# Eight mask products of a mixture-of-experts layer: two expert pairs in one PSUM bank, low parts on VectorE over all rows

## The edit

- The chunk c of two neighbouring pairs goes to one bank: the first pair's product to rows 0 to 63, the second's to rows 64 to 127, each with the 64 columns of `mask_l` that are its own. There are four such banks' worth instead of eight, with as many matmuls as before; the hidden rows are computed behind the first of them instead of behind the second.
- ScalarE copies all 128 rows: to `mask_w` rounded, and to `mask_t` scaled by a column of 0 and 1 that is 1 in the rows of the third copy. There are three `mask_t` buffers instead of two.
- The low part moves from GpSimd to VectorE: `mask_w = mask_w * low_rows + mask_t` over all rows, with `low_rows` -1 in the third copy's rows and +1 elsewhere. That gives `mask_t - mask_w` in the third copy's rows and leaves the others as they are. It stands in four places of VectorE's order.
- `mask_w` is not cleared by GpSimd at the start any more, and ScalarE's copies stand at other places in its order.

```diff
-        mask_chunks = [(A["w_gu"][:, p, k, c * CHUNK:(c + 1) * CHUNK], 2 * p + c)
-                       for p in range(PAIRS) for c in range(2) for k in range(KH)]
+        mask_chunks = [(A["w_gu"][:, 2 * pp + odd, k, c * CHUNK:(c + 1) * CHUNK], 2 * (2 * pp + c) + odd)
+                       for pp in range(PAIRS // 2) for c in range(2) for odd in range(2) for k in range(KH)]
...
                 wait(pe, mask_done, n - 1)
-                p, c = divmod(n, 2)
+                pp, c = divmod(n, 2)
                 inside = [s for s in SEGMENTS if c * CHUNK <= s[0] < (c + 1) * CHUNK]
-                for k in range(KH):
-                    j = n * KH + k
-                    pe.wait_ge(mask_chunk_in[j % NMASK], 16 * (j // NMASK + 1))
-                    weights = mask_raw[j % NMASK]
-                    for at, width, e in inside:
-                        at -= c * CHUNK
-                        last = mm(bank_y[n % 2][:, at:at + width], mask_l[:, k, p // 2, e, :], weights[:, at:at + width],
-                                  (k, at) == (0, 0), k == KH - 1)
-                last.then_inc(mask_full, 1)
+                for odd in range(2):
+                    rows = slice(64 * odd, 64 * odd + 64)
+                    for k in range(KH):
+                        j = (n * 2 + odd) * KH + k
+                        pe.wait_ge(mask_chunk_in[j % NMASK], 16 * (j // NMASK + 1))
+                        weights = mask_raw[j % NMASK]
+                        for at, width, e in inside:
+                            at -= c * CHUNK
+                            last = mm(bank_y[n % 2][rows, at:at + width], mask_l[:, k, pp, e, rows], weights[:, at:at + width],
+                                      (k, at) == (0, 0), k == KH - 1)
+                    last.then_inc(mask_full, 1)
...
-            for n in range(2):
-                mask_mm(n)
+            mask_mm(0)
             hidden_rows()
-            for n in range(2, 2 * PAIRS):
+            for n in range(1, PAIRS):
                 mask_mm(n)
...
+            def mask_low(n):
+
+                pp, c = divmod(n, 2)
+                dst = mask_w[:, pp, c * CHUNK:(c + 1) * CHUNK]
+                dve.wait_ge(mask_done, n + 1)
+                stt(out=dst, in0=dst.bitcast(F32), scalar=low_rows[:, 0:1], in1=mask_t[n % 3], op0=ALU.mult, op1=ALU.add)\
+                    .then_inc(mask_ready, 1)
...
             squared(3)
+            mask_low(0)
             radius(2)
...
                 chunk_scale(n)
+            for n in (1, 2):
+                mask_low(n)
             x2_low()
             top_k_start()
             top_k_end()
             hidden(0, SW[0], 0, shared_bank(0, 1))
+            mask_low(3)
             soft_start()
...
-                p, c = divmod(n, 2)
-                o = 64 * (p % 2)
-                act.wait_ge(mask_full, n + 1)
-                if n == 0:
-                    act.wait_ge(mask_zero, 1)
-                wait(act, mask_ready, n - 1)
-                fn(mask_t[n % 2][o + 32:o + 48, :], bank_y[n % 2][o + 32:o + 48, 0:CHUNK], ACT.Copy)
-                fn(mask_w[o:o + 48, p // 2, c * CHUNK:(c + 1) * CHUNK], bank_y[n % 2][o:o + 48, 0:CHUNK], ACT.Copy)\
-                    .then_inc(mask_done, 1)
+                pp, c = divmod(n, 2)
+                act.wait_ge(mask_full, 2 * n + 2)
+                if n == 2:
+                    act.wait_ge(z_ready, SLABS)
+                if n == 3:
+                    act.wait_ge(mask_ready, 1)
+                fn(mask_t[n % 3], bank_y[n % 2][:, 0:CHUNK], ACT.Identity, scale=small[:, 7:8])
+                fn(mask_w[:, pp, c * CHUNK:(c + 1) * CHUNK], bank_y[n % 2][:, 0:CHUNK], ACT.Copy).then_inc(mask_done, 1)
...
-            for n in (0, 1):
-                mask_parts(n)
+            mask_parts(0)
             squares(2)
             square_sine()
-            mask_parts(2)
             set_of("natural_log_exp_and_others")
             modulus(2)
             squares(3)
-            mask_parts(3)
+            mask_parts(1)
             root_logarithm(2)
             modulus(3)
             inverse_root(2)
             root_logarithm(3)
-            for n in (4, 5):
-                mask_parts(n)
             inverse_root(3)
-            for n in (6, 7):
-                mask_parts(n)
+            mask_parts(2)
+            mask_parts(3)
             factor_copy(2)
...
-            masks_low(range(2 * PAIRS), re_ready, 3)
```

More of the change, by code:

```diff
@@ L136, in build @@
         b2 = [tile(acts, 20), tile(late, 27)]
-        mask_t = [tile(late, 15)[:, 0:CHUNK], late[:, 512 * 19 - CHUNK:512 * 19]]
+        mask_t = [tile(late, 15)[:, 0:CHUNK], late[:, 512 * 19 - CHUNK:512 * 19], tile(late, 26)[:, 0:CHUNK]]
         mask_raw = [tile(late, 20 + i)[:, 0:CHUNK] for i in range(NMASK)]
@@ L170, in build @@
             "half_decay", "full_decay", "two_decay", "less_decay", "half_turns", "tiny"))
-        half_pi, log_half, spare = sb("half_pi", [P, 1]), sb("log_half", [P, 1]), sb("spare", [P, 1])
+        half_pi, log_half, spare, low_rows = (sb(n, [P, 1]) for n in ("half_pi", "log_half", "spare", "low_rows"))
         inv_i, inv_f = sb("inv_i", [P, E], I32), sb("inv_f", [P, E])
@@ L208, in build @@
             "wg_full", "wg_ready", "bias_full", "bias_ready", "prep_e", "prep_l", "prep_done", "onehot_done")
-        chunk_hi, chunk_rest, chunk_scaled, mask_full, mask_ready, mask_done, mask_zero = named(
-            "chunk_hi", "chunk_rest", "chunk_scaled", "mask_full", "mask_ready", "mask_done", "mask_zero")
+        chunk_hi, chunk_rest, chunk_scaled, mask_full, mask_ready, mask_done = named(
+            "chunk_hi", "chunk_rest", "chunk_scaled", "mask_full", "mask_ready", "mask_done")
         var1, rs1_ready, xn_ready, xt_full, xt_ready, gx_full, ga_full, th_ready, tg_ready, sums_ready, step_turned = named(
@@ L487, in mask_mm @@
                 wait(pe, mask_done, n - 1)
-                p, c = divmod(n, 2)
+                pp, c = divmod(n, 2)
                 inside = [s for s in SEGMENTS if c * CHUNK <= s[0] < (c + 1) * CHUNK]
-                for k in range(KH):
-                    j = n * KH + k
-                    pe.wait_ge(mask_chunk_in[j % NMASK], 16 * (j // NMASK + 1))
-                    weights = mask_raw[j % NMASK]
-                    for at, width, e in inside:
-                        at -= c * CHUNK
-                        last = mm(bank_y[n % 2][:, at:at + width], mask_l[:, k, p // 2, e, :], weights[:, at:at + width],
-                                  (k, at) == (0, 0), k == KH - 1)
-                last.then_inc(mask_full, 1)
+                for odd in range(2):
[9 more added lines that the diff above has]
+                    last.then_inc(mask_full, 1)
             def out_bias():
-                pe.wait_ge(mask_done, 2 * PAIRS)
+                pe.wait_ge(mask_done, PAIRS)
                 for s in range(SUB):
@@ L650, in first_low_rank_mask @@
             def first_low_rank_mask():
-                pe.wait_ge(mask_ready, 2 * PAIRS)
+                pe.wait_ge(mask_ready, PAIRS)
                 low_rank_mask(0, 0)
@@ L1161, in _ @@
             ts(prep[:, 2:3], a_par[:, 0:1], 0.0, None, ALU.max)
+            ts(low_rows[:], small[:, 7:8], -2.0, 1.0, ALU.mult, ALU.add)
             link(ts(half_turns[:], a_par[:, 1:2], 1.0 / (4 * math.pi), None, ALU.mult))
@@ L1613, in chunk_low @@
                     tt(lo, raw_of(n), hi.bitcast(F32), ALU.subtract).then_inc(chunk_done[n % NRAW], 1)
[L1615 to L1627, removed]
             def hid_rest(N, m, j):
@@ L1643, in _ @@
             link(nc.gpsimd.memset(powers[:, 1, :], -0.5))
-            nc.gpsimd.memset(mask_w[:].bitcast(F32), 0.0).then_inc(mask_zero, 1)
             nc.gpsimd.memset(stack[:].bitcast(F32), 0.0).then_inc(stack_zero, 1)
@@ L1767, in lay_out @@
     small[:, 6] = np.arange(P) % E
+    small[:, 7] = np.arange(P) % 64 // 16 == 2
     d = {"w_gu": w_gu, "w_sgu": w_sgu, "w_router": rows(a["L0_ffn_gate_weight"].T),
```

## The computation

```python
def expert(muW, gW, gqa, gqb, gs, uW, uqa, uqb, us, dW, dqa, dqb, ds, w):
    xe = x + w @ muW.T                                   # w: 8 routing weights of a token
    gate = jax.nn.silu(_fused_linear(xe, gW, gqa, gqb, gs, w))
    up = _fused_linear(xe, uW, uqa, uqb, us, w)
    return _fused_linear(gate * up, dW, dqa, dqb, ds, w)
...
x = x + _layernorm(_L0_attn_ref(_layernorm(x, axis=-1), ...), axis=-1)   # a gated complex recurrence
x = x + _layernorm(_L0_ffn_ref(_layernorm(x, axis=-1), ...), axis=-1)    # 8 experts and a shared one
```

## Where the time went without the edit

| | |
|---|---|
| time, median of 2 runs | 272.92 us (271.64 to 274.2) |
| the profiled execution's own time | 271.66 us |
| span of its slowest core (8 cores: 265.0 to 269.9) | 269.9 us |
| TensorE busy | 228.9 us (85%) |
| VectorE busy | 154.4 us (57%) |
| ScalarE busy | 126.3 us (47%) |
| GpSimd busy | 106.9 us (40%), 11.1 of it the eight low parts of the masks (1,382 ns each) |
| chain that ended last | PE 55%, DVE 22%, POOL 8%, ACT 8%, issue 4%, DMA 3% |

### One profiled run, no edit

One profiled execution on the slowest core, in us unless ns is written; L12 is line 12 of the kernel. 1 busy time (PEld: TensorE's weight loads), 2 busy tenths in 40 slices (PEclk: granted clock), 3 DMA queues, 4 the chain that ended last, 5 costly groups with the idle time before them and its releaser, 6 DMA issues.

```text
span 269.9 us, 3380 instructions; the slowest of 8 cores (265.0 to 269.9 us)
## 1 busy us (share of the span) xinstructions
PE 228.9 (85%) x1194; PEld 163.6 (61%) x1194; DVE 154.4 (57%) x349; ACT 126.3 (47%) x210; POOL 106.9 (40%) x105
## 2 busy tenths in 40 slices
PE   8685027599999799969968999999999999999990
PEld 3442023269979799826354565768577756876780
DVE  1679968999165899796966931641153125213235
ACT  4057556814886841450049677353545154302200
POOL 6110022000171143032775739497295828510412
PEclk9999755979999755997999999999999999999996
DMA  5589300000043420250304203630143020000002
GB/s 126 176 246 272 137 0 0 0 4 0 2 146 86 135 74 0 59 151 5 104 0 128 79 1 98 227 114 18 43 153 104 0 92 3 0 2 0 0 0 78
DMA packets 13746, 19.31 MB, mean 72 GB/s; under 512 B 1697, under 2 KB 12066, under 8 KB 13730
## 3 DMA queue, kind: packets, MB, share of 16 engines
q1 hardware_dynamic: 13442, 18.97, 23.6%
q10 hardware_dynamic: 288, 0.14, 0.2%
HBM read 18.57 MB, written 0.52 MB: 71 GB/s over the span
## 4 chain that ended last, share of the span: by engine, by line
PE 55%; DVE 22%; POOL 8%; ACT 8%; issue 4%; DMA 3%; DVEq 0%; ACTq 0%
PE bank_yy L396 21%; PE bank_g L396 9%; PE bank_ab L396 9%; PE bank_u L396 7%; PE bank_d L396 6%; POOL hid_lo L1593 3%; DMA early<-in_x 3%; PE bank_r L396 3%; ACT late L1280 2%; DVE bn L802 2%; DVE late L991 2%; POOL rs L1593 1%; DVE early L818 1%; DVE tmp L1109 1%; ACT acts L1280 1%
## 5 line engine op out<-in xcount | busy, mean ns | idle before, releaser
L396 PE MATMUL bank_yy<-late 128*128 128x128 f32 (+2 forms) x192 | 28.4, 321 | 1.8 <-ACT mask_w L1280 1.2
L396 PEld LDWEIGHTS bank_yy<-late 128*128 128x128 f32 x192 | 28.1, 236 | 2.6 <-issue 2.6
L1593 POOL TENSOR_TENSOR hid_lo<-tmp,hid_hi 128x512 fp32r<-128x512 f32 (+1 forms) x15 | 20.7, 1391 | 20.6 <-ACT hid_hi L1280 20.6
L1101 DVE TENSOR_TENSOR tmp<-tmp,bank_r 128x512 f32<-128x512 f32 (+1 forms) x12 | 8.2, 687 | 34.7 <-ACT tmp L1280 26.0
L1593 POOL TENSOR_TENSOR raw<-raw,gu_hi 128x480 f32<-128x480 f32 x16 | 20.5, 1303 | 9.6 <-ACT gu_hi L1280 9.6
L1593 POOL TENSOR_TENSOR var_eps<-mv,powers 128x2 f32<-128x2 f32 (+1 forms) x10 | 2.5, 254 | 47.1 <-DVE mv L806 47.1
L1593 POOL TENSOR_TENSOR mask_w<-late,mask_w 16x480 fp32r<-16x480 f32 x8 | 11.1, 1382 | 20.2 <-ACT mask_w L1280 20.1
L1280 ACT ACTIVATE hid_hi<-tmp 128x512 fp32r<-128x512 f32 (+1 forms) x15 | 9.3, 633 | 20.7 <-DVE tmp L1109 20.6
L396 PE MATMUL bank_u<-late,wg 128*128 128x512 f32 x16 | 10.2, 772 | 8.3 <-ACT late L1280 3.9
L1593 POOL TENSOR_TENSOR raw<-raw,sgu_hi 128x352 f32<-128x352 f32 x4 | 3.6, 942 | 29.9 <-ACT sgu_hi L1280 29.9
L414 PE MATMUL bank_yy<-ident,early 128*128 128x128 f32 x24 | 4.1, 325 | 13.0 <-DVE early L818 13.0
(11 more groups left out here) (356 smaller groups left out, 690.9 us busy)
## 6 DMA issues: line engine op xcount, KB each, us to landing
late<-in_w_gu SPq DMA_DIRECT2D x16, 240.0 KB, 2.9
raw<-in_w_gu SPq DMA_DIRECT2D x16, 240.0 KB, 2.8
early<-in_x SPq DMA_DIRECT2D x3, 512.0 KB, 7.4
raw<-in_w_down SPq DMA_DIRECT2D x4, 256.0 KB, 3.7
raw<-in_w_qb SPq DMA_DIRECT2D x4, 224.0 KB, 2.9
raw<-in_s_qb SPq DMA_DIRECT2D x4, 224.0 KB, 3.8
raw<-in_w_sgu SPq DMA_DIRECT2D x4, 176.0 KB, 7.8
raw<-in_w_dqa SPq DMA_DIRECT2D x4, 160.0 KB, 2.3
```

The source lines that it names most:

```text
L396: return nc.tensor.matmul(out, lhs, rhs, start=start, stop=stop, skip_group_check=True)
L1101: tt(t[0:m, :], t[0:m, :], bank_r[0:m, :], ALU.mult).then_inc(srep_taken, 1)
L1593: return nc.gpsimd.tensor_tensor(out, a, b_, op)
```

## Forecast, written ahead of the run

TensorE's chain was taken to end the mask stage at 114.04 us, VectorE only about 1.4 us behind; VectorE's 112.7 - 2 - 3.7 = 107.0 gains 7.0. From 272.9, gain mostly kept: 266.0 us, range 262.5 to 270.5.

## Measured

Change in run time: -2.7%.

The changed kernel takes 262.96 us (median of 11 runs), the kernel before 271.36 us (median of 10); the ratio is 0.9734, 95% interval 0.9685 to 0.9782. Some executions are slow as a whole, with a lower clock on the cores of one die (two of the ten before took over 279 us), and the ratios are worked out without them, so that they differ a little from the quotients of the medians, which count every run. The profiled execution's spans are 256.8 to 263.2 us by core; before they were 265.0 to 269.9 us. The page of the changed kernel shows its slowest core, core 3, which began the masks 4.0 to 6.4 us later than the other cores, so times inside it are best counted from the first mask matmul.

A forecast was written before the change was run, and what follows sets the result against it.

The forecast's parts named there:

- The gain in the stage: Masks to the sum over the state: VectorE reaches the sum at about 107.0 us, 7.0 earlier than 114.04.
- GpSimd's work beside VectorE: Late in the mask stage: without GpSimd's mask parts, four VectorE operations of 1.57 to 1.69 us shrink, 3.7 us in all.
- TensorE's time in the masks: Mask matmuls: as many streamed columns, 2.7 us per old mask at full clock, masks ending at about 97 us.
- ScalarE's share: Mask copies: eight instead of sixteen, no wait before the table load; VectorE's third-slab root and what follows about 2 us earlier.
- My sum at 107.0 us: End of the mask stage: VectorE reaches the sum over the state at about 112.7 - 2 - 3.7 = 107.0 us.
- The clock: TensorE, masks to token sum: full clock gains 7 us; if it halves, token sum ends near 111 and 3 us remain.
- TensorE's idle stretch of 1.2 us: Mask stage: TensorE's wait for ScalarE's fourth mask, about 1.2 us; clock at 0.50 from 94.7 to 105.2 after it.
- The low parts ahead of the router: VectorE after the sum: two low parts, about 1.3 us, fit its idle time or cost up to 0.6.
- idle time of 2.15 us: VectorE's idle time ahead of the router, 2.15 us, taken to hold two low parts of about 1.3 us.

## Looking back

### Why the prediction was right, and where its steps missed

The forecast was 266.0 us, 262.5 to 270.5; the kernel takes 262.96 us (ratio 0.9734, 0.9685 to 0.9782). The direction held, and so did the mechanism: VectorE's chain shortened, by GpSimd's silence and by ScalarE's fewer copies. Three terms of the sum were mis-sized. The gain in the stage was larger than forecast and the loss behind it too; that the misses have opposite signs is luck, as without the loss the kernel took 260.80 us, which lies below the range. The stage below is the stretch on each core from the first mask matmul to VectorE's sum over the state.

**The main cause.** VectorE's chain ends the stage, and the change made it 9.1 us shorter: 41.11 us before on cores at the full clock, 31.97 us after on all eight. Runs with one part each split this. With GpSimd's low parts cut out of the kernel before, the stage fell to 37.14 us, 4.0 us less. With only the mask weights cut to 64 columns it fell to 39.29 us, 1.8 us less. With both it was 35.34 us. The 3.4 us that remain to 31.97 are VectorE's waits for ScalarE: with both edits VectorE still stood idle for 3.7 us in four waits, and behind the first 5 us of the stage the changed kernel has none of them. What else the change does accounts for them: half as many copies on ScalarE, and no third mask ahead of its table load, which comes 7.05 instead of 10.57 us after the first mask matmul. The size of this share is the remainder, not measured by an edit of its own.

**GpSimd's work beside VectorE, forecast 3.7 us.** Right: 4.0 us with GpSimd's work cut out of the kernel before, on cores at the full clock. In the kernel before, four late VectorE operations took 1.57 to 1.69 us beside GpSimd's low parts; after the change the same ones take 0.69 us. Putting the low parts back on GpSimd in the changed kernel made the stage 38.24 us, 6.3 us longer, with four operations in a row at 1.68 us. The cost is larger there because VectorE has no waits left into which a part of it could fall, so the split of the gain hangs on the order in which the parts are taken. The Trainium skill's page "Advanced Engine Details and Errata", section "GPSIMD Details", states that GpSimd shares a read and a write interface with VectorE and conflicts with VectorE's instructions that have two inputs in SBUF; the traces agree, as the slowed operations are of that kind, and VectorE's reciprocals, which have one input, stayed at 0.95 us beside the same GpSimd work. About one operation is slowed for each of GpSimd's, not every one beside it: in the kernel before one took 0.68 us wholly within GpSimd's time.

**TensorE's time in the masks, forecast to stay at 2.7 us per old mask: the step that failed.** I counted streamed columns alone, which the change leaves as they were. But each of these short matmuls brings its own weights, and those shrank from 128 to 64 columns: two masks took 5.46 us at the full clock before and 3.83 us with 64 columns, and the mean weight load at the full clock went from 192 to 137 ns. The Trainium skill's page "TensorE: Matmul & The Clock Gate", section "LDWEIGHTS (loading the stationary operand)", states that the time of a weight load goes by its number of columns; the trace agrees in direction.

**ScalarE's share, forecast about 2 us: mis-sized through the step above.** VectorE's decay sum of the third slab, which waits for ScalarE, began 18.56 us after the first mask matmul before and 13.80 us after, 4.8 us earlier. Six of ScalarE's sixteen copies stood ahead of its table load before, two stand there now. With masks as slow as I had counted, ScalarE would have waited for the second bank: with the weights 128 columns wide in the changed kernel it waited 2.79 us there, the decay sum began 16.14 us after the first mask matmul, 2.4 us earlier than before, and the stage was 34.73 us at the full clock. My sum at 107.0 us meant a stage of 35.3 us, so the forecast fits the change without its narrow weights. These took the wait away.

**The clock, forecast 7 us at the full clock and 3 us if it halves.** It stayed full in the masks on all eight cores after the change. The price was real, but not in the kernel before: its halved cores had a stage of 42.06 to 42.32 us against 41.11 to 41.13 on the others, about 1 us, because VectorE was nearly as late. With GpSimd's work cut out of the kernel before, the halved cores stayed at 41.95 to 42.31 us while the others went to 37.14; with wide weights in the changed kernel five cores halved and had 39.18 to 41.71 us against 34.73. So on a core whose clock halves, VectorE's gain shows only together with the narrow weights. I had set the halved clock behind TensorE's idle stretch of 1.2 us; that this stretch is the reason is not borne out, as four cores of the kernel before had it too (1.1 to 1.25 us) and kept the full clock.

**The low parts ahead of the router, forecast "fit, or cost up to 0.6 us": failed.** They cost 2.2 us: with these two cut out, the kernel took 260.80 us. I had summed them at 0.65 us each into idle time of 2.15 us, but 0.62 us of that was another operation's, and VectorE's wait there was 1.51 us. One of the two met GpSimd and took 1.55 us, and they pushed the low part of x, on the chain of waits, deeper into GpSimd's work (3.29 instead of 2.30 us), so that the router's scores came 1.5 us later. Another 0.8 us went by the end of the router: TensorE waited 2.56 instead of 1.05 us for the low part of x, and its granted clock was 0.51 instead of 1.00 in the 3 us behind.

Together: 9.1 to 10.4 us gained in the stage instead of 7.0, and 0.9 us lost behind it on the median core of the trace (1.7 us when only the cores with an early normalization are compared). The medians of the times differ by 8.4 us, and the ratio of 0.9734 stands for 7.2 us of 271.36.

### What to carry to other kernels

A GpSimd operation on few rows holds up VectorE as long as one on all rows (1.69 us instead of 0.69 beside one of 16x480 and beside one of 128x480), so small fix-ups on 16 rows belong where VectorE has no two-input operations, or on VectorE itself, in one operation over all rows. When a stage has two engines that end within 1 us of each other, price both as if the other were gone: here, narrow weights alone gave 1.8 us on the cores at the full clock, silencing GpSimd alone gave 4.0 us there and nothing on the other cores, and the change, which did both and halved ScalarE's copies, gave 9 to 10 on all. Idle time counted in an engine's rows is only free if nothing else stands in it and what is put there doesn't meet a neighbour's work.

### What the runs showed that I had not expected

Short float32 matmuls of 128 weight columns ran at a clock of 0.50 for the later masks on 4, 5 and 4 of 8 cores (the kernel before, the changed one with wide weights, and the one before without GpSimd's work); the other cores, with the same instructions, stayed at 1.00. With 64 columns in the changed kernel no core fell there, although TensorE had idle stretches of up to 1.78 us waiting for loads. In the kernel before with 64 columns the clock did fall for a short while on most cores, next to waits of 1.9 and 3.2 us, and cost nothing, as VectorE was later. What decides between the cores is left open.

The stage of the changed kernel is the same on eight cores to 0.02 us, although they begin it up to 6.4 us apart (68.31 to 74.70 us): VectorE alone sets its end, and TensorE's waits for loads, the longest of them 1.10 to 1.78 us by core, no longer reach it. Its clock did not fall in this stage, so no run shows what a fall would cost there.
